# Staged expert weights, layer-norm lows and a gradient sum: three pieces of a fused MoE and memory-scan kernel reordered

**Profile.** One profiled execution on the slowest core, in us unless ns is written; L12 is line 12 of the kernel. 1 busy time (PEld: TensorE's weight loads), 2 busy tenths in 40 slices (PEclk: granted clock), 3 DMA queues, 4 the chain that ended last, 5 costly groups with the idle time before them and its releaser, 6 DMA issues.

```text
span 1336.4 us, 23677 instructions
## 1 busy us (share of the span) xinstructions
PE 1135.1 (85%) x7836; PEld 856.9 (64%) x7836; DVE 737.3 (55%) x1637; ACT 670.3 (50%) x1472; POOL 456.0 (34%) x532
## 2 busy tenths in 40 slices
PE   3881599999976999999999998899786999999850
PEld 2770488888863565565564554466675888888750
DVE  4866543334344778778778856245475333434453
ACT  6853255555533655655656645354362555555420
POOL 4581433334050322323313010022184333331576
PEclk9996699999987999999999999899797999999985
DMA  8641698889330111111111100445272566674344
GB/s 296 159 127 64 148 248 199 215 209 197 98 103 21 48 44 36 48 34 46 48 32 48 17 16 17 126 95 127 63 284 68 137 147 156 152 154 101 99 146 149
DMA packets 202851, 151.00 MB, mean 113 GB/s; under 512 B 156145, under 2 KB 184434, under 8 KB 201970
## 3 DMA queue, kind: packets, MB, share of 16 engines
q1 hardware_dynamic: 188818, 111.83, 31.9%
q0 software_dynamic: 13632, 37.24, 10.9%
q10 hardware_dynamic: 288, 0.42, 0.1%
HBM read 65.57 MB, written 46.66 MB: 84 GB/s over the span
## 4 chain that ended last, share of the span: by engine, by line
PE 65%; DVE 12%; DMA 7%; POOL 6%; ACT 5%; issue 4%; SPq 0%; POOLq 0%; DVEq 0%; ACTq 0%
PE ps L691 15%; PE ps L766 6%; PE ps L767 6%; PE ps L768 6%; PE ps L785 6%; PE ps L786 6%; PE ps L787 6%; PE ps L945 4%; PE ps L971 4%; DMA dyn<-dyn 4%; PE ps L912 4%; POOL dyn L605 3%; DVE dyn L1330 1%; DVE ov_lo L1330 1%; PE ps L979 1%
## 5 line engine op out<-in xcount | busy, mean ns | idle before, releaser
L1330 DVE SCALAR_TENSOR_TENSOR dyn<-dyn 128x512 f16<-128x512 f32 (+1 forms) x228 | 166.7, 736 | 313.5 <-ACT dyn L1050 313.4
L1090 ACT ACTIVATE dyn<-ps,cst 128x256 f32<-128x256 f32 x440 | 182.5, 465 | 287.8 <-PE ps L768 262.7
L766 PE MATMUL ps<-dyn,ov_hi 128*128 128x256 f16 x880 | 245.9, 279 | 21.9 <-DMA dyn<-dyn 21.9
L785 PE MATMUL ps<-ov_hi,dyn 128*128 (+1 forms) x880 | 243.0, 276 | 20.7 <-DVE dyn L1330 20.7
L593 POOL DMA_INDIRECT dyn<-xd,token x156 | 154.9, 993 | 277.6 <-DMA dyn<-dyn 192.8
L767 PE MATMUL ps<-dyn,ov_hi 128*128 128x256 f16 x880 | 246.1, 280 | 0.0
L768 PE MATMUL ps<-dyn,ov_lo 128*128 128x256 f16 x880 | 245.9, 279 | 0.0
L786 PE MATMUL ps<-ov_hi,dyn 128*128 (+1 forms) x880 | 242.9, 276 | 0.0
L787 PE MATMUL ps<-ov_lo,dyn 128*128 (+1 forms) x880 | 242.8, 276 | 0.0
L605 POOL DMA_INDIRECT dyn<-yg,gidx x128 | 128.8, 1006 | 116.2 <-DMA yg<-dyn 76.1
L1050 ACT ACTIVATE dyn<-dyn 128x512 f16<-128x512 f32 (+1 forms) x236 | 155.4, 659 | 17.6 <-DVE dyn L1631 2.7
(11 more groups left out here) (218 smaller groups left out, 1784.9 us busy)
## 6 DMA issues: line engine op xcount, KB each, us to landing
yg<-dyn SPq DMA_DIRECT2D x78, 256.0 KB
b<-w_experts SPq DMA_DIRECT2D x10, 512.0 KB, 4.3
spill_hi<-ov_hi SPq DMA_DIRECT2D x9, 512.0 KB, 3.3
spill_lo<-ov_lo SPq DMA_DIRECT2D x9, 512.0 KB, 4.6
x<-x_in SPq DMA_DIRECT2D x8, 512.0 KB, 10.6
dyn<-w_experts SPq DMA_DIRECT2D x8, 512.0 KB, 4.1
xd<-dyn SPq DMA_DIRECT2D x8, 512.0 KB, 3.5
qd<-b SPq DMA_DIRECT2D x8, 512.0 KB, 2.6
```

Source lines behind the costliest of these rows:

```text
L766: pe.matmul(dst, we_hi[:, w], moving(0, c), start=c == 0, stop=False)
L785: pe.matmul(dst, hh(u)[:, k, tok], we_hi[:, w], start=k == 0, stop=False)
L1090: act.activation(gel[:, k, :], P[(u % 2) * 2 + g][:, (k % 2) * TR:(k % 2 + 1) * TR], ACT.Gelu, scale=1.0 / (SX * SW), bias=cst[:, bass.ds( ...
L1330: return dve.scalar_tensor_tensor(dst, src, scale, hi, ALU.mult, ALU.subtract)
```

**Old kernel.**

- time before, median of 3 runs: 1334.81 us (1332.43 to 1338.06)
- profiled execution: own time, span: 1338.24 us, 1336.4 us
- TensorE matmul busy: 1135.1 us, 85%
- VectorE busy: 737.3 us, 55%
- ScalarE busy: 670.3 us, 50%
- GpSimd busy: 456.0 us, 34%
- chain that ended last, by engine: PE 65%, DVE 12%, DMA 7%, POOL 6%, ACT 5%, issue 4%
- of it, the ones matmuls of the ln gradient (L979): 1%

**Computes.**

```python
def ffn(h):                       # 512 hidden units, 8 experts, top 2, one shared expert
    p = softmax(h @ router_w + router_b)
    top_p, top_i = top_k(p, 2)
    shared = gelu(h @ sw1 + sb1) @ sw2 + sb2
    mixed = sum_k top_p[k] * (gelu(h @ rw1[top_i[k]] + rb1[top_i[k]]) @ rw2[top_i[k]] + rb2[top_i[k]])
    return shared + mixed

def memory(h):                    # 8 chunks of 64 positions, one gradient step in each
    k, v = rmsnorm(silu(h @ wk.T)) * kn, silu(h @ wv.T)
    q = rmsnorm(silu(h @ wq.T)) * qn
    for c in range(8):            # w0, w1, ln: memory; alpha, theta, eta: gates of the chunk
        g = grad(mean(theta * (v[c] - (k[c] + rmsnorm(silu(k[c] @ w0.T) @ w1.T) * ln)) ** 2))
        g *= min(1 / (norm(all of g) + 1e-6), 1)
        surprise = eta * surprise - g
        w0, w1, ln = (1 - alpha) * (w0, w1, ln) + surprise
    return q + rmsnorm(silu(q @ w0.T) @ w1.T) * ln

x = x + 0.5 * ffn(layernorm(x))
x = x + memory(layernorm(x))
x = x + 0.5 * ffn(layernorm(x))
```

**Modification.** Lows of blocks 1 to 7 in the front move from GpSimd's list to VectorE's. The queue of loads takes blocks 2 and 3 earlier, transposes block 0 ahead of the loads of blocks 4 to 7, and issues the load of the third set of weights after those. VectorE's split of weights 0 to 3 moves up in its list, those of 4 to 6 stay or move by one place; ScalarE's split of weights 4 and 5 moves one tile later. Router, choice and placement steps move by one tile. In the scan, four products that TensorE summed with four matmuls against ones are first added by GpSimd, and one matmul remains. Pairs of semaphores of small GpSimd steps become one semaphore with two counts; the waits are on the same steps.

```diff
@@ -322,12 +322,7 @@
 
         ln_st, ln_mv, ln_sc, ln_xn = (ev("front_stats", NT), ev("front_mean_var", NT), ev("front_scale_shift", 4),
                                       ev("front_xn", NT))
-        xh_ok, xl_ok, xl_pool = ev("front_hi"), ev("front_lo"), ev("front_lo_by_pool")
-
-        def front_lo(f):
-            if 1 <= f < NM:
-                return xl_pool.sem, xl_pool.at(f - 1)
-            return xl_ok.sem, xl_ok.at(0 if f == 0 else f - NM + 1)
+        xh_ok, xl_ok = ev("front_hi"), ev("front_lo")
         fx_ld = [ev(f"front_transposed{i}", 16) for i in range(4)]
         xd_st = [ev(f"front_rows{i}_stored", 16) for i in range(2)]
         lg_ps = ev("logits_in_psum", NB)
...
@@ -466,16 +461,18 @@
             load_x(0)
             load_weights(0)
             load_x(1)
+            load_x(2)
             load_weights(1)
-            for M in range(2, NM):
+            load_x(3)
+            front_out(0, 0)
+            for M in range(4, NM):
                 load_x(M)
+            load_weights(2)
             sp.wait_ge(dve_c.sem, dve_c.at(0, 4))
             sp.dma_start(xd[NOROW:NOROW + 1, :], zero[0:1, :]).then_inc(zdum.sem, 16)
-            for M in range(NM):
+            for M in range(1, NM):
                 front_out(0, M)
-                if M == 0:
-                    load_weights(2)
-                elif M == 6:
+                if M == 6:
                     load_weights(3)
             for k in range(4, NU):
                 load_weights(k)
...
@@ -565,11 +562,6 @@
                 pool.wait_ge(ln_sc.sem, ln_sc.at(f, 3))
                 pool.tensor_tensor(f_nb[i], none, f_mr[i], ALU.subtract).then_inc(ln_sc.sem, 1)
 
-            def front_low(f):
-                pool.wait_ge(xh_ok.sem, xh_ok.at(f))
-                pool.tensor_tensor(xhl(f)[:, :, 1, :], xnf(f), xhl(f)[:, :, 0, :], ALU.subtract)\
-                    .then_inc(xl_pool.sem, 1)
-
             def row_one_hots(n):
                 pool.wait_ge(rt.sem, rt.at(2 * n))
                 tok = cst[:, C_TOK:C_TOK + NCOL]
@@ -612,13 +604,9 @@
                     done = [r for r in range((n + 1) * NTILE) if r % 2 == s]
                     pool.wait_ge(y_st[s].sem, y_st[s].at(len(done) - 1))
 
-            for f in range(4):
+            for f in range(NM):
                 front_scale(f)
             pool.wait_ge(c_in.sem, c_in.at(0))
-            for f in range(1, NM):
-                front_low(f)
-                if f + 3 < NM:
-                    front_scale(f + 3)
             row_one_hots(0)
             gather_tiles(0)
             all_stored(0)
...
+
+            def ln_sum(c):
+                pool.wait_ge(q_ok.sem, q_ok.at(c))
+                pool.tensor_tensor(yn[:, 0:2, :], yn[:, 0:2, :], yn[:, 2:4, :], ALU.add).then_inc(q_sum.sem, 1)
+                pool.wait_ge(q_sum.sem, q_sum.at(c, 1))
+                pool.tensor_tensor(yn[:, 0, :], yn[:, 0, :], yn[:, 1, :], ALU.add).then_inc(q_sum.sem, 1)
 
             attn_rstd(0)
             gather(0, 1)
...
@@ -664,14 +658,15 @@
                 if c + 2 < NM:
                     gather(0, c + 2)
                 q_rms(c)
+                ln_sum(c)
                 if c + 1 < NM:
                     k_rms(c + 1)
...
@@ -807,17 +802,21 @@
             router(0, 0)
             for u in range(2 * BEFORE[0]):
                 next_tile(u)
-                if 1 <= u <= 3:
-                    router(0, u)
-                elif u == 5:
+                if u == 1:
+                    router(0, 1)
+                elif u == 3:
+                    router(0, 2)
+                elif u == 4:
+                    router(0, 3)
+                elif u == 6:
                     router(0, 4)
+                    router(0, 5)
                     positions(0)
-                elif u == 6:
-                    router(0, 5)
                 elif u == 7:
                     router(0, 6)
+                elif u == 8:
                     router(0, 7)
-                elif u == 9:
+                elif u == 10:
                     positions(1)
             tokens(0)
             for i in range(NTILE):
@@ -974,10 +973,8 @@
                 if more:
                     transpose_k(c + 1)
                     gates(c + 1)
-                for j in range(NT):
-                    pe.wait_ge(q_ok.sem, q_ok.at(c, j + 1))
-                    last = pe.matmul(PB[3][:, 0:D], ones, yn[:, j, :], start=j == 0, stop=j == NT - 1)
-                last.then_inc(dln_ps.sem, 1)
+                pe.wait_ge(q_sum.sem, q_sum.at(c))
+                pe.matmul(PB[3][:, 0:D], ones, yn[:, 0, :], start=True, stop=True).then_inc(dln_ps.sem, 1)
                 if more:
                     pe.wait_ge(g_th.sem, g_th.at(c + 1))
                 pe.wait_ge(dw_sq.sem, dw_sq.at(c))
...
@@ -1064,7 +1061,7 @@
                 f = n * NM + M
                 act.wait_ge(ln_sc.sem, ln_sc.at(f))
                 if f >= 2:
-                    act.wait_ge(*front_lo(f - 2))
+                    act.wait_ge(xl_ok.sem, xl_ok.at(f - 2))
                 for j in range(NT):
                     act.activation(xnf(f)[:, j, :], x[:, M, j, :], ACT.Identity, scale=f_rs[f % 4][:, j:j + 1],
                                    bias=f_nb[f % 4][:, j:j + 1]).then_inc(ln_xn.sem, 1)
@@ -1114,11 +1111,14 @@
                 hidden(u)
                 if u + 2 < NM:
                     front_high(0, u + 2)
-                else:
+                elif u in (6, 7):
                     split_weights(u - 4)
-                if u == 10:
+                elif u == 10:
                     router_exp(0)
-            split_weights(8)
+                if u >= 9:
+                    split_weights(u - 5)
+            for k in range(7, NU):
+                split_weights(k)
             for i in range(NTILE):
                 hidden(routed_at(i))
                 if i == 5:
...
@@ -1576,36 +1576,37 @@
             low(sb2h[32:64, :], lnf[32:64, :], sb2h[32:64, :], SW).then_inc(sb2_l.sem, 1)
             front_norm(0, 2)
             front_low(0, 0)
+            split_weights(0)
             front_norm(0, 3)
-            split_weights(0)
             for u in range(2 * BEFORE[0]):
                 next_tile(u)
                 if u < 4:
                     front_norm(0, u + 4)
-                elif u == 4:
+                if u < 7:
+                    front_low(0, u + 1)
+                if u == 4:
+                    split_weights(1)
+                elif u == 5:
                     choose(0, 0, 0)
                     choose(0, 0, 1)
-                elif u == 5:
-                    split_weights(1)
-                elif u == 6:
+                elif u == 7:
                     place_rows(0, 0)
-                elif u == 7:
                     split_weights(2)
                 elif u == 8:
+                    split_weights(3)
+                elif u == 9:
                     choose(0, 1, 0)
                     choose(0, 1, 1)
-                elif u == 9:
-                    split_weights(3)
                 elif u == 10:
+                    split_weights(4)
+                elif u == 11:
                     place_rows(0, 1)
-                    split_weights(4)
-                else:
                     split_weights(5)
             row_one_hots(0)
             choice_weights(0)
             place_experts(0)
+            split_weights(6)
             half_one_hots(0, 0)
-            split_weights(6)
             half_one_hots(0, 1)
             split_weights(7)
             tokens(0)
```

More of the change, by code:

```diff
@@ L355, in macaron_kernel @@
         w0h, w0l = ev("w0_hi"), ev("w0_lo")
-        s_st, s_mv, s_ve, s_rs, s_xn = (ev("attn_stats", NT), ev("attn_mean_var", NT), ev("attn_var_eps"),
-                                        ev("attn_rstd"), ev("attn_xn", NT))
+        s_st, s_mv, s_rs, s_xn = (ev("attn_stats", NT), ev("attn_mean_var", NT), ev("attn_rstd_steps", 2),
+                                  ev("attn_xn", NT))
         s_xh, s_xl = ev("attn_hi"), ev("attn_lo")
@@ L362, in macaron_kernel @@
         kv_ps, kv_s = ev("kv_in_psum", NT), ev("kv_silu", NT)
-        k_sq, k_ve, k_ri = ev("key_square", NT), ev("key_ms_eps"), ev("key_rms_inv")
+        k_sq, k_ri = ev("key_square", NT), ev("key_rms_steps", 2)
         k_ok, kv_ok = ev("key_done", NT), ev("k_minus_v")
         q_ps, q_s, q_sq = ev("q_in_psum", 2), ev("q_silu", 2), ev("query_square", NT)
-        q_ve, q_ri, q_done = ev("query_ms_eps"), ev("query_rms_inv"), ev("query_done", NT)
+        q_ri, q_done = ev("query_rms_steps", 2), ev("query_done", NT)
         q_hi, q_lo, q_st, xq_ok = ev("q_hi"), ev("q_lo"), ev("query_stored", 16), ev("queries_added")
@@ L372, in macaron_kernel @@
         hc_ok, d2_ok = ev("one_minus_hidden", NT), ev("silu_derivative", NT)
-        y_ps, y_sq, y_ve, y_ri = ev("y_in_psum", 2), ev("y_square", NT), ev("y_ms_eps", 2), ev("y_rms_inv", 2)
+        y_ps, y_sq, y_ri = ev("y_in_psum", 2), ev("y_square", NT), ev("y_rms_steps", 4)
```

(30 more changed lines are left out.)

**Predicted.** The prediction took the front to be bound by a handshake around two weight staging buffers, and the scan's ones matmuls to lie on the chain of waits. 1334.8 less 20 (front) and 10 (scan) was given as 1304.5 us, range 1295 to 1318.

**Effect.** Change in run time: -1.5%.

The changed kernel took 1312.86 us (median of 4 runs, 1310.29 to 1313.83) beside 1333.62 us (4 runs) for the kernel before: the ratio is 0.9848, 95% interval 0.9826 to 0.9871. That is 20.8 us, where 30 us had been forecast.

The account below looks back on a forecast made before the run.

Parts of the forecast that it names:

- the front's term: Front, about 0 to 153 us: new order ends the twelfth tile 23 us earlier, less added work; 20 us taken.
- The main cause of the gain: Front: ScalarE waits for loads VectorE's low split just permitted; one or two tiles of time end the twelfth near 95 us.
- The first transpose and the lows on VectorE: Front: transpose some 2 us earlier; seven low halves of 1.19 us mostly fit beside ScalarE but may delay row stores.
- The step that failed: Front, behind the last tile: one block of row placement now comes there, costing about 2.7 us.
- The ln sums: Scan: two of eight ones matmuls remain, saving about 1.25 us a step, 10 us in eight; GpSimd's adds fit.
- case for the other side: Front and scan: VectorE's lows delay every tile, GpSimd's adds stall VectorE, giving 1343 us; slower by over 0.5%: 0.02.

**Why the prediction was right in its sign and range, and too high in its gain.**

**The sum.** Forecast were 1304.5 us (1295 to 1318), 20 us from the front and 10 us from the scan. (The forecast's own sum, 1334.8 less 20 and 10, is 1304.8; the 0.3 us change nothing.) Measured were 1312.9 us, 0.9848 of before (0.9826 to 0.9871). In the traces the front gave 10.2 us up to the token table, which came at 133.24 us in place of 143.42, and the scan 9.6 us. The sign and the range held; the front's term was twice too large.

**Why the kernel is faster.** Between the first twelve tiles ScalarE no longer stands still for loads of expert weights that VectorE's split has only just permitted. With the other changes of the front, some of which cost time, this brought the token table forward by 10.2 us. In the scan, two matmuls in place of eight sum the products of the ln gradient, which brought 9.6 us.

**The main cause of the gain: right.** The forecast said that ScalarE stood still for loads that VectorE's low split had only just permitted, and that one or two tiles of room between split, load and split would end this. Before, it waited 7.55 and 8.60 us for two loads; after the change those waits are gone and its last hidden copy of the first twelve tiles ends 19.3 us earlier, at 98.9 us (forecast: near 95). With only the splits put back at their old tiles, ScalarE waited 10.85 and 6.08 us again and the kernel took 1329.4 us in place of 1312.9. So the places of the splits are worth 16.5 us beside the same kernel without them, and they are the largest part of the result. This is more than the 10.2 us that the front gained in all, because its other changes by themselves put the table of tokens 6.5 us later, at 149.9 us in place of 143.4.

The diff shows which room counted, with the sets of weights counted from 0. The load of set 5 waits for VectorE's split of set 3, which stood at the same tile as ScalarE's split of set 5; now two tiles lie between them. The load of set 6 waits for VectorE's split of set 4, and has one tile of room now. ScalarE's split of set 6 moved by a tile as those of 4 and 5 did, though the account of the change names only 4 and 5. It is the one that had waited 8.60 us.

**The first transpose and the lows on VectorE.** ScalarE's first hidden values began at 21.86 us in place of 24.88, 3 us earlier, where some 2 us had been forecast for the transpose. That the lows mostly fit beside ScalarE held too: it waited 1.25 and 3.43 us for row stores, and with these lows back on GpSimd the last hidden copy ended 2.1 us earlier and the kernel took 1311.9 us, no measurable difference. With the splits at their old tiles none of the transpose's gain reached the end.

**The step that failed: what stands behind the last tile.** The forecast took the 25.2 us from the last hidden copy to the token table as VectorE's work alone and added 2.7 us of row placement, 27.9 us together. It came to 34.3 us. GpSimd makes 32 row one-hots for the same table. They took 31.8 us before and ended at 104.0 us, 29.6 us before TensorE's first token matmul at 133.6 us. After the change they started 6.2 us later, as the row placement ahead of them had moved by one tile, took 51.0 us and ended at 129.3 us, and TensorE's 64 token matmuls (3.84 us) could start only then; VectorE, done with its last split at 127.9 us, stood idle for 5.37 us. With 8 of the 32 moved to VectorE the table came 2.65 us earlier although VectorE had 2.38 us more to do; the distance was 30.6 us then, 28.2 without those 2.38. With the splits at their old tiles, where nobody waited for the one-hots, it was 27.8 us. Both are near the forecast 27.9. So the work of VectorE behind the last tile was well sized, and a second path that had had 29.6 us of slack became the longer one.

The rest of the miss is the last hidden copy, 3.9 us later than forecast, at 98.9 us. The forecast let the tiles follow each other every 5.5 to 6 us. Three of the last five did (5.5 to 6.0 us), and two took 7.5 and 7.9 us. In the last one ScalarE does the router's exponentials between two table loads of 1.28 us each, for which the forecast had no term. The lows on VectorE took part in it too, as the 2.1 us above show.

**Why that path grew.** Pulling the tiles together put VectorE's wide work behind the tiles, instructions of 1000 elements and more that follow each other without a pause, beside GpSimd's one-hots. Before, these were done when it began. VectorE was busy for 60% of the stretch of the one-hots before, and for 89% after. With the splits at their old tiles it was busy for 52%, and the same 32 instructions, started at nearly the same moment (79.1 and 78.3 us), took 32.8 us. A single one-hot took 0.79 us beside an idle VectorE, even with DMA busy for 0.92 of the time, and 0.79 to 1.27 us beside short VectorE instructions. Beside two wide ones (105.47 to 110.13 us) one took 4.59 us and ended 0.6 us behind the second of them, and another took 3.98 us while DMA was at 0.00. So it isn't DMA, and it is the wide instructions more than the busy share. The Trainium skill says, on the page "SBUF — State Buffer" under "Who interferes with whom", that a VectorE instruction with two SBUF inputs contends with a GpSimd instruction that reads SBUF, and that what they share is an exclusive lock. The trace agrees in that each side made the other wait. But it also shows that the one-hot of 4.59 us did not get its turn when the first of the two wide instructions ended, and while ten of them ran back to back (114.75 to 127.87 us), GpSimd ended only four one-hots. That it is this port, and not another effect of wide VectorE instructions, is the page's statement; no run took the second input away.

**The ln sums: right.** Forecast were 1.25 us in each of eight steps and no loss from GpSimd's adds. Measured were 1.2 us a step (the stretch from the first step's norm matmul to the last one's is 352.1 us, and was 360.4) and 9.6 us in all, and with the four summing matmuls put back the kernel took 1325.5 us in place of 1312.9. The adds were mis-sized, under 3 us forecast and 3.58 + 0.80 measured, beside VectorE's instruction of 2.61 us and those behind it. They still ended at 604.9 us, 5.8 us before TensorE reached its matmul at 610.6. The forecast's case for the other side had GpSimd's adds stall VectorE. They did, 3.15 us in place of 1.67 for four instructions, but the steps were no longer for it: the gain of 1.2 us a step is within 0.1 of the 1.29 us by which the matmuls shrank (1.97 less 0.68).

**What stays open.** The two traces differ by 24.4 us of span and the medians by 20.8. The first routed matmul comes 10.2 us earlier, the scan's first ones matmul 13.4 us (459.0 in place of 472.4), its last norm matmul 23.1 us and the end 24.4 us. So 3.2 us between token table and scan and 1.3 us behind the scan lie in no part that was accounted for above. Some 0.7 us of it is TensorE's clock: the routed tiles, behind waits of 9.9 and 10.7 us, began with 3.1 us at the low granted level (0.50, 1.2 GHz) in place of 4.4 us, and half of the difference of 1.3 us is saved. The rest stays open: from the table to the scan's first ones matmul it was 329.0 us before, 325.8 us in the changed kernel and 326.0 to 327.3 us in the four kernels made from it, so it is not all chance. What they all share, and no run took back, are the merged semaphores, the order of the loads and the moved router steps. Single runs of one kernel differ by 2 to 7 us.

**What to carry to other kernels.**

In a ring of staging buffers handled by two in-order engines, count for every load which split frees its buffer and which split waits for it, and leave at least one tile of other work between the two; here that was worth 16.5 us beside the same kernel without it. When you compress a stretch, list every producer of the value at its end with its slack, not only the one that was last: one with 29.6 us of slack ended up last. And take the duration of a GpSimd instruction from a stretch where VectorE runs the kind of instructions that it is going to run beside it, wide ones above all.

**What was not expected of the hardware.**

GpSimd's rate depends strongly on what VectorE runs. 32 instructions of 128x128 took 31.8 us with VectorE 60% busy, 32.8 us at 52%, and 51.0 us at 89%. One alone took 0.79 us beside an idle VectorE or mostly short instructions, and up to 4.59 us beside wide ones; in 13.1 us of ten wide VectorE instructions without a pause GpSimd ended four. VectorE did the same instruction in 0.30 us (2.38 us for eight). Both sides pay: GpSimd's add of 512 elements took 3.58 us where its subtraction of 1024 had taken 2.12, and the four VectorE instructions beside the adds took 3.15 us in place of the 1.67 us that they took with the adds left out.
